# Two transformer layers on eight cores: score loops exchanged, recurrence gates by tanh, and a new order of calls on all engines

**Profile.** The page is one execution under the profiler, slowest core; times in us unless marked ns, Lnnn a source line. Parts: engine busy times, 40 slices in busy tenths (PEclk is TensorE's granted clock), DMA queues, the critical chain, the costliest instruction groups (busy, mean ns, idle before and its releaser), DMA issues.

```text
span 238.8 us, 5395 instructions; the slowest of 8 cores (236.2 to 238.8 us)
## 1 busy us (share of the span) xinstructions
PE 211.6 (89%) x1960; PEld 165.5 (69%) x1960; DVE 178.5 (75%) x377; ACT 159.2 (67%) x426; POOL 93.6 (39%) x109
## 2 busy tenths in 40 slices
PE   0599999999989999986689999997999999979981
PEld 0455978779977798752367776565779797669970
DVE  2458998769666869779776878778849984667983
ACT  2798479989889787488659459785958582312320
POOL 6300106503762044306645246968461551101520
PEclk9999999999999999999979999999999999999998
DMA  5999986999004934608002003320520200000000
GB/s 110 320 327 351 350 261 177 259 307 319 12 0 117 245 128 130 159 1 191 32 0 62 8 0 99 101 66 1 160 107 3 66 3 0 0 3 4 22 3 22
DMA packets 8665, 27.02 MB, mean 113 GB/s; under 512 B 1088, under 2 KB 1856, under 8 KB 8512
## 3 DMA queue, kind: packets, MB, share of 16 engines
q1 hardware_dynamic: 8640, 26.68, 37.2%
HBM read 26.42 MB, written 0.26 MB: 112 GB/s over the span
## 4 chain that ended last, share of the span: by engine, by line
PE 61%; DVE 11%; issue 11%; POOL 6%; ACT 5%; DMA 2%; SPq 1%; DVEq 0%; POOLq 0%; ACTq 0%
PE ps L76 9%; PE ps L78 9%; PE ps L77 9%; PE ps L660 6%; PE ps L1475 5%; PE ps L1491 4%; PE ps L520 3%; PE ps L1019 3%; PE ps L642 3%; DMA columns<-in_columns 2%; PE ps L1457 2%; PE ps L978 2%; DVE x_residual L1708 1%; POOL oss_keys_values_then_gqa L1442 1%; PE ps L296 1%
## 5 line engine op out<-in xcount | busy, mean ns | idle before, releaser
L76 PE MATMUL ps<-xT_parts,oss_weights_then_experts 128*128 128x128 f16 x184 | 31.7, 219 | 0.0
L78 PE MATMUL ps<-xT_parts,oss_weights_then_experts 128*128 128x128 f16 x184 | 31.7, 219 | 0.0
L77 PE MATMUL ps<-xT_parts,oss_weights_then_experts 128*128 128x128 f16 x184 | 31.7, 219 | 0.0
L268 DVE SCALAR_TENSOR_TENSOR oss_weights_then_experts<-staging_ring,oss_weights_then_experts 128x768 f16<-128x768 f32 (+1 forms) x23 | 23.9, 1055 | 2.7 <-ACT oss_weights_then_experts L257 2.7
L286 POOL TENSOR_TENSOR small<-small,neghalf 128x1 f32<-128x1 f32 x12 | 6.7, 560 | 45.4 <-DVE small L281 45.4
L257 ACT ACTIVATE oss_weights_then_experts<-staging_ring 128x768 f16<-128x768 f32 (+1 forms) x23 | 21.0, 931 | 3.0 <-PE ps L660 3.0
L1673 POOL TENSOR_TENSOR retention_then_experts<-gqa_weights,retention_then_experts 128x512 f16<-128x512 f32 (+1 forms) x10 | 10.2, 1022 | 31.7 <-ACT retention_then_experts L1667 31.6
L1708 DVE SCALAR_TENSOR_TENSOR x_residual<-ps,retention_then_experts,x_residual 128x256 f32<-128x256 f32 x34 | 16.4, 483 | 7.0 <-PE ps L78 5.6
L1442 POOL TENSOR_TENSOR oss_keys_values_then_gqa<-oss_keys_values_then_gqa,keys_and_tables 128x1024 f32<-128x1024 f32 x8 | 16.4, 2048 | 12.4 <-DVE keys_and_tables L1437 12.4
L1428 ACT ACTIVATE oss_keys_values_then_gqa<-ps,keys_and_tables 128x256 f32<-128x256 f32 x32 | 17.8, 574 | 2.8 <-DVE keys_and_tables L1417 2.5
L613 POOL TENSOR_TENSOR work<-work,small 128x512 f32<-128x512 f32 x8 | 10.0, 1256 | 23.9 <-DVE small L608 23.9
(11 more groups left out here) (258 smaller groups left out, 696.4 us busy)
## 6 DMA issues: line engine op xcount, KB each, us to landing
staging_ring<-in_piece SPq DMA_DIRECT2D x22, 512.0 KB, 9.7
staging_ring<-in_piece SPq DMA_DIRECT2D x17, 384.0 KB, 3.3
gqa_weights<-in_piece SPq DMA_DIRECT2D x8, 512.0 KB, 8.7
oss_weights_then_experts<-in_piece SPq DMA_DIRECT2D x4, 512.0 KB, 10.1
gqa_weights<-in_ret_weights SPq DMA_DIRECT2D x1, 1024.0 KB, 15.9
x_residual<-in_x SPq DMA_DIRECT2D x2, 128.0 KB, 2.5
ctxT_raw<-in_piece SPq DMA_DIRECT2D x1, 256.0 KB, 5.3
out<-x_residual SPq DMA_DIRECT2D x2, 128.0 KB, 1.7
```

The source lines that it names most:

```text
L76: nc.tensor.matmul(out, a[0], b[0], start=start, stop=False, skip_group_check=True)
L77: nc.tensor.matmul(out, a[0], b[1], start=False, stop=False, skip_group_check=True)
L78: return nc.tensor.matmul(out, a[1], b[0], start=False, stop=stop, skip_group_check=True)
L268: self.nc.vector.scalar_tensor_tensor(out=self.parts[i][1], in0=self.slot(i), scalar=WS if i != CTX else 1.0, in1=self.parts[i][0], op0=AL ...
```

**Starting point.**

| | before |
|---|---|
| time of the slowest core, median of three runs | 240.94 us |
| span of the profiled execution, slowest core (core 2) | 238.8 us |
| spans of the eight cores | 236.2 to 238.8 us |
| TensorE busy | 211.6 us, 89% |
| VectorE busy | 178.5 us, 75% |
| ScalarE busy | 159.2 us, 67% |
| GpSimd busy | 93.6 us, 39% |
| granted TensorE clock, core 2 | 0.990 of full speed |
| DMA | 27.02 MB, mean 113 GB/s |

**Reference program.**

```python
# recurrence
gate_x = sigmoid(block_diagonal_linear(x, ig_w, ig_b))
gate_a = sigmoid(block_diagonal_linear(x, ag_w, ag_b))
log_a = -8.0 * gate_a * softplus(a_param)
a, a_square = exp(log_a), exp(2.0 * log_a)
multiplier = where(first_token, 1.0, sqrt(1.0 - a_square))
h_t = a_t * h_(t-1) + x_t * gate_x_t * multiplier_t
# retention, 16 heads of 16 channels, one chunk of 128 tokens
scores = einsum('bhtd,bhsd,hts->bhts', q, k, mask)
o = scale * einsum('bhts,bhsd->bhtd', scores, v)
```

**Modification.** Retention's score matmuls run through the four tiles in the outer loop and through the two strips of 32 rows in the inner one. The recurrence computes its sigmoids as half of one plus tanh of half the argument, and moves the halves into the constants. Its activation tables are loaded by hand, and the compiler's own loads fall away. The calls of all five engines, and the loads of the weights, stand in a new order.

```diff
     def act_softplus(self, act):
+        act.preload_act_table_set("natural_log_exp_and_others")
...
         nc.scalar.activation(self.lnp, self.mag, ACT.Ln, bias=1.0).then_inc(self.s_act, 1)
+        act.preload_act_table_set("exp_and_others")
...
     def dve_coef(self, dve):
+        nc.vector.tensor_scalar(self.half_bias, self.both_biases, 0.5, None, ALU.mult).then_inc(self.s_coef, 1)
...
-        nc.vector.tensor_scalar(self.coef2, self.pos, -16.0, None, ALU.mult).then_inc(self.s_coef, 1)
-        nc.vector.tensor_scalar(self.coef, self.pos, -8.0, None, ALU.mult).then_inc(self.s_coef, 1)
+        nc.vector.tensor_scalar(self.coef2, self.pos, -8.0, None, ALU.mult).then_inc(self.s_coef, 1)
+        nc.vector.tensor_scalar(self.coef, self.pos, -4.0, None, ALU.mult).then_inc(self.s_coef, 1)
...
-                self.c.nc.scalar.activation(out[:, k, :], self.c.bank(self.GATE_BANKS[gate])[:, k * T:(k + 1) * T], ACT.Sigmoid,
-                                            bias=bias[:, k:k + 1]).then_inc(self.s_act, 1)
+                self.c.nc.scalar.activation(out[:, k, :], self.c.bank(self.GATE_BANKS[gate])[:, k * T:(k + 1) * T], ACT.Tanh, scale=0.5,
+                                            bias=self.half_bias[:, at:at + 1]).then_inc(self.s_act, 1)
...
-            nc.scalar.activation(self.square[:, k, :], self.gate_a[:, k, :], ACT.Exp,
-                                 scale=self.coef2[:, k:k + 1]).then_inc(self.s_act, 1)
+            nc.scalar.activation(self.square[:, k, :], self.gate_a[:, k, :], ACT.Exp, scale=self.coef2[:, k:k + 1],
+                                 bias=self.coef2[:, k:k + 1]).then_inc(self.s_act, 1)
...
-        nc.scalar.activation(flat(self.square), flat(self.square), ACT.Sqrt, bias=1.0).then_inc(self.s_act, 1)
+        act.preload_act_table_set("sqrt_and_others")
+        nc.scalar.activation(flat(self.square), flat(self.square), ACT.Sqrt, scale=0.25, bias=self.c.quarter).then_inc(self.s_act, 1)
+        act.preload_act_table_set("exp_and_others")
...
-        self.c.nc.vector.tensor_tensor(flat(self.xT), flat(self.xT), flat(self.gate_x), ALU.mult).then_inc(self.s_dve, 1)
+        self.c.nc.vector.scalar_tensor_tensor(out=flat(self.xT), in0=flat(self.gate_x), scalar=1.0, in1=flat(self.xT), op0=ALU.add,
+                                              op1=ALU.mult).then_inc(self.s_dve, 1)
...
     def pe_scores(self, pe, b, f):
-        for i in range(2):
-            r = 2 * f + i
-            rows = slice(32 * r, 32 * r + 32)
-            for j in range(4):
+        for j in range(4):
+            for i in range(2):
+                rows = slice(32 * (2 * f + i), 32 * (2 * f + i) + 32)
                 ins = c.nc.tensor.matmul(c.bank(i)[:, j * S:(j + 1) * S], self.qk[rows, 4 + j, :], self.qk[rows, j, :],
                                          start=j == 0, stop=True, skip_group_check=True)
...
     def _(sp):
-        rec.load(sp, 0)
         rec.load(sp, 1)
         c.load_piece(sp, CTX)
         c.load_columns(sp)
+        rec.load(sp, 0)
+        c.load_piece(sp, WK + 1)
         c.load_piece(sp, WK)
-        c.load_piece(sp, WK + 1)
-        c.load_piece(sp, WV)
         c.load_piece(sp, WK + 2)
         c.load_piece(sp, WV + 1)
+        c.load_piece(sp, WV)
...
     def _(pe):
         rec.pe_transpose(pe)
         rec.pe_gates(pe)
+        cross.pe_job(pe, 1)
         cross.pe_job(pe, 0)
-        cross.pe_job(pe, 1)
         cross.pe_job(pe, 2)
...
+        ret.pe_x(pe, 1)
+        ret.pe_values(pe, 1, ffn)
         gqa.pe_transpose_queries(pe, 0)
-        ret.pe_x(pe, 1)
-        gqa.pe_scores(pe, 0)
-        ret.pe_values(pe, 1, ffn)
-        gqa.pe_transpose_queries(pe, 1)
         ret.pe_project(pe, 1, 0)
         ret.pe_project(pe, 1, 1)
+        gqa.pe_scores(pe, 0)
+        ret.pe_scores(pe, 1, 0)
+        gqa.pe_transpose_queries(pe, 1)
+        gqa.pe_queries(pe, 2, ffn)
+        ret.pe_scores(pe, 1, 1)
...
     def _(act):
         rec.act_softplus(act)
+        c.hi(act, WK + 1)
+        c.hi(act, CTX)
         rec.act_xT(act)
-        c.hi(act, CTX)
         c.hi(act, WK)
-        c.hi(act, WK + 1)
-        rec.act_sigmoid(act)
+        rec.act_tanh(act)
         c.hi(act, WK + 2)
         rec.act_decay(act)
         rec.act_root(act)
...
     def _(dve):
+        rec.dve_stats(dve, 1)
         rec.dve_stats(dve, 0)
-        rec.dve_stats(dve, 1)
+        c.norm_apply(dve, 0, 0)
         c.norm_apply(dve, 1, 0)
-        c.norm_apply(dve, 0, 0)
         rec.dve_coef(dve)
+        c.lo(dve, WK + 1)
         c.lo(dve, CTX)
+        rec.dve_gated(dve)
         c.lo(dve, WK)
-        c.lo(dve, WK + 1)
         c.lo(dve, WK + 2)
-        cross.dve_value(dve, 0)
-        rec.dve_gated(dve)
         rec.dve_neg(dve)
```

More of the change, by code:

```diff
@@ L147, in __init__ @@
         self.veps, self.rstd = small.take([P, B], F32), small.take([P, B], F32)
+        self.quarter = small.take([P, 1], F32)
         self.small = small
@@ L325, in __init__ @@
         self.mag, self.lnp, self.pos, self.coef, self.coef2 = (c.small.take([P, KT], F32) for _ in range(5))
+        self.half_bias = c.small.take([P, 2 * KT], F32)
     def load(self, sp, b):
@@ L434, in dve_scan @@
         dve.wait_ge(self.s_act, self.ROOT)
-        nc.vector.memset(first[1], 1.0).then_inc(self.s_dve, 1)
+        nc.vector.memset(first[1], 0.5).then_inc(self.s_dve, 1)
         dve.wait_ge(self.s_dve, 4)
@@ L1750, in _ @@
+        c.load_piece(sp, WQ[2])
+        c.load_piece(sp, WO[0])
+        c.load_piece(sp, FFN_IN + 3)
+        c.load_piece(sp, WO[2])
+        c.load_tables(sp)
+        c.load_piece(sp, FFN_IN + 1)
         c.load_rows(sp)
-        c.load_piece(sp, WQ[2])
-        c.load_piece(sp, WO[3])
-        c.load_piece(sp, FFN_IN)
+        c.load_piece(sp, FFN_IN + 4)
+        c.load_piece(sp, GK_CTX)
+        c.load_piece(sp, FFN_IN + 2)
         ret.load_weights(sp)
-        c.load_piece(sp, FFN_IN + 1)
@@ L1785, in _ @@
-        c.load_piece(sp, MOE + 8)
-        c.load_piece(sp, MOE + 10)
+        c.load_piece(sp, WO[3])
+        c.load_piece(sp, GQ[1])
+        c.load_piece(sp, GQ[3])
+        ret.load_projection(sp, 3)
+        c.load_piece(sp, MOE + 3)
+        c.load_piece(sp, MOE + 4)
+        c.load_piece(sp, MOE)
+        c.load_piece(sp, MOE + 6)
+        c.load_piece(sp, MOE + 2)
+        ret.load_projection(sp, 0)
+        c.load_piece(sp, MOE + 1)
+        c.load_piece(sp, MOE + 9)
+        ret.load_projection(sp, 1)
@@ L1807, in _ @@
         cross.pool_probs(pool, 2)
+        cross.pool_probs(pool, 3)
+        gqa.pool_keys(pool, 0)
+        cross.pool_probs(pool, 4)
+        cross.pool_probs(pool, 5)
+        c.norm_pow(pool, 0, 2)
+        cross.pool_probs(pool, 6)
+        cross.pool_probs(pool, 7)
+        c.norm_pow(pool, 0, 3)
         ret.pool_zero_values(pool, cross)
-        cross.pool_probs(pool, 3)
-        cross.pool_probs(pool, 4)
-        gqa.pool_keys(pool, 0)
         ret.pool_mask(pool)
[L1813 to L1819, removed]
         gqa.pool_keys(pool, 2)
@@ L1824, in _ @@
         gqa.pool_keys(pool, 4)
+        c.norm_pow(pool, 1, 3)
         gqa.pool_rms(pool, 0)
         gqa.pool_rotate(pool, 0)
[L1827 removed]
+        gqa.pool_masks(pool)
+        gqa.pool_rms(pool, 1)
         gqa.pool_rotate(pool, 1)
[L1829 removed]
+        gqa.pool_probs(pool, 0)
+        gqa.pool_rotate(pool, 2)
+        ret.pool_rms(pool, 1)
+        gqa.pool_rotate(pool, 3)
+        c.norm_pow(pool, 1, 4)
         gqa.pool_rms(pool, 2)
[L1831 to L1834, removed]
         gqa.pool_rms(pool, 3)
[L1836 removed]
         gqa.pool_probs(pool, 1)
[L1838 removed]
         gqa.pool_probs(pool, 2)
@@ L1896, in _ @@
         cross.pe_scores(pe, 2)
+        cross.pe_mix(pe, 0)
+        cross.pe_job(pe, 13)
+        cross.pe_project(pe, 0)
+        cross.pe_transpose(pe, 1)
         cross.pe_queries(pe, 4)
-        cross.pe_job(pe, 13)
-        cross.pe_job(pe, 14)
+        gqa.pe_job(pe, 0, cross, ffn)
+        cross.pe_scores(pe, 3)
         cross.pe_job(pe, 15)
[L1901 to L1906, removed]
         cross.pe_mix(pe, 1)
         cross.pe_transpose(pe, 2)
+        cross.pe_queries(pe, 5)
         cross.pe_scores(pe, 4)
+        cross.pe_job(pe, 14)
         cross.pe_project(pe, 1)
@@ L1912, in _ @@
         cross.pe_transpose(pe, 3)
-        cross.pe_queries(pe, 5)
+        cross.pe_queries(pe, 6)
+        cross.pe_scores(pe, 5)
         cross.pe_project(pe, 2)
         cross.pe_mix(pe, 3)
-        cross.pe_scores(pe, 5)
+        cross.pe_queries(pe, 7)
         cross.pe_project(pe, 3)
-        cross.pe_queries(pe, 6)
         cross.pe_transpose(pe, 4)
+        cross.pe_scores(pe, 6)
         gqa.pe_keys(pe, 0)
+        cross.pe_mix(pe, 4)
+        ret.pe_total(pe, cross)
         ffn.pe_x(pe, 0, cross)
+        cross.pe_transpose(pe, 5)
         ffn.pe_side(pe, 0, 0, 0, cross, ret)
+        cross.pe_project(pe, 4)
+        ffn.pe_side(pe, 0, 1, 0, cross, ret)
+        gqa.pe_job(pe, 1, cross, ffn)
```

(126 more changed lines are left out.)

480 lines of the change are left out of this document (200 added, 280 removed).

**Forecast.** TensorE was taken to bound the kernel. From 240.9 us, less 3.0 for score loops, plus 1.4 for the late start, less 0.8 for interleaving, came 238.5 us, with a range of 235.3 to 241.5 us.

**Outcome.** The kernel now needs 2.6% more time.

The changed kernel is slower: median 247.23 us over four runs (245.87, 246.31, 248.15 and 262.20 us), against 240.97 us for four runs of the kernel before (240.83 to 241.16 us). The ratio is 1.0255, with a 95% interval of 1.0229 to 1.0282, so some 6.1 us.

A forecast was written before the change was run, and what follows sets the result against it.

The forecast's parts named there:

- TensorE bounds the kernel: Whole kernel: TensorE sets the time, being busy 23.55 of 24.00 us between 10 and 34 us.
- The exchanged score loops: Retention's four score calls: two row strips in turn halve each from 1.64 to 0.82 us; 3.3 us less, counted 3.0.
- Tanh and the tables by hand: Recurrence on ScalarE: two table loads of 1.28 us go, but TensorE was busy throughout, so almost nothing gained.
- The late start: Start of the kernel: splits ahead of the copy feeding the gates make TensorE's dense work begin about 1.4 us later.
- The new interleaving: 100 to 136 us: retention's sequence 1 moved before a query group may take 0.8 of 7.0 idle us.
- loose stretch: 100 to 136 us, the one stretch behind the start where TensorE was not dense: busy 29.04 of 36.00 us.
- The strongest other side: Score passes do not overlap, new orders make TensorE wait, only the 1.4 us start cost stays: 242.3 us; slower had chance 0.19.

**Why the prediction was wrong.**

The forecast was 238.5 us, faster. The kernel took 247.23 us, slower by 2.55%. The main cause is the new order of calls and loads. With the changed code and everything in the old order, the kernel took 237.20 us, 0.9869 of the time before; with the new order it takes 1.0255 of it. So the order costs 9.3 us, and the code gives 3.2. With the old order kept for all that begins before 100 us (and one call behind it moved), the time was 240.05 us, and with the old order for the first 50 us alone it was 245.37 us (one run): some 5.6 of the 9.3 us come from what begins between 50 and 100 us.

The traces say where the time goes. As a mean of the eight cores, the changed kernel's span is 7.4 us longer than that of the same code in the old order (241.6 against 234.2 us). Of these, 3.1 us are idle time of TensorE from 75 to 100 us, 2.3 its idle time before 34 us, 1.2 its own busy time for the same passes, with more of it at half clock, and 0.8 the stretch behind its last matmul; what is left cancels.

- **TensorE bounds the kernel.** This held. Its busy time fell by 1.1 us and its idle time grew: by the traces, as a mean of the eight cores and up to its last matmul, from 22.2 to 26.2 us. Of the 4.0 us added, 3.3 lie between 75 and 110 us (from 1.6 to 4.9 us, and 4.8 to 5.2 on each single core).

- **The exchanged score loops: four calls at half the time, 3.3 us, counted 3.0.** The mechanism held and the size was too large. Passes of the two strips now start in pairs, 6 to 7 ns apart, and the next pair follows after 105 ns. A call fell from 1.71 to 1.16 us, by 0.55 and not by 0.82, so 2.2 us in all. Two things in the trace keep it from half. The old loops overlapped in part already: most of their passes followed each other after 112 ns, but around the change of strip three pairs started 4 to 6 ns apart. And both calls hold a gap of some 210 ns near their start and a last pass of 270 ns, which pairing does not shorten. The estimate took half of the call from the bare count of strips. The Trainium skill (TensorE: Matmul & The Clock Gate, "The mechanism" under Part 3) says that a weight load overlaps a running matmul only where the two are on different row groups, and that passes on different tiles run at once. The pairs 6 to 7 ns apart agree with it; the gain here is a factor of 1.47 for two strips.

- **Tanh and the tables by hand: almost nothing.** Nothing in the runs speaks against it, but it was not measured alone. All of the changed code gave 3.2 us in the old order. The score calls account for 2.2 (TensorE's busy time, a mean of the cores, fell from 210.4 to 208.2 us); a wait of 1.4 us at 164 us of the kernel before is gone in that run too, and which of the code changes took it away was not tried.

- **The late start: 1.4 us.** The mechanism held. The copy that feeds the gates begins at 11.06 instead of 9.15 us, behind two splits as foreseen. The start is 1.9 us later, and putting the first 13 us back bought 0.8 us (245.51 against 246.31 us by medians, 1.0221 against 1.0255 by ratios, with intervals that overlap), or 1.9 us by the mean span of a core (240.0 against 241.9 us). So the 1.4 us is neither confirmed nor refuted.

- **The new interleaving takes 0.8 us out of the loose stretch.** This is the step that failed. The loose stretch of 100 to 136 us has 6.9 us idle, as before (29.06 us busy of 36, against 29.04). Behind 110 us TensorE's idle time, up to its last matmul and as a mean of the cores, fell from 10.0 to 8.6 us, but with the old order and the changed code it fell further, to 7.8 us, so the order took nothing out there. The prediction looked for what the new order could fill there, and not for what it took away from dense stretches. There it opened waits: on the slowest cores TensorE was idle 2.6 us instead of 0.4 from 34 to 70 us, and 3.4 instead of 1.0 from 70 to 100 us (means of the cores: 1.6 instead of 0.5, and 3.6 instead of 0.9). Sequence 0 ends its cross-attention 8 us later (its last projection began at 73.4 instead of 65.4 us): 4.6 us of that is idle time of TensorE up to there, the late start included, and 3.4 us is busy time, most of it the last two query calls of sequence 1 (1.5 us each), which now stand ahead of it in the list. Its feed-forward and retention follow 8 to 12 us later. Sequence 1's cross-attention, which lay in retention's short waits, is no later (its projection 6 began at 90.5 instead of 91.5 us) and so is used up. Three waits lie bare, 1.65, 1.67 and 1.44 us, at 93, 96 and 105 us. With the old order kept up to 50 us they are all there; with it kept up to 100 us all three are gone, and TensorE was busy 28.29 of 30 us from 70 to 100 us. That the missing work of sequence 1 is what bares them is read from the lists and the traces; no run put those calls back alone.

- **The clock was left out.** On all eight cores the granted clock fell to half, 1.2 GHz, at 92 to 106 us, amid these waits, and stayed there for 3.4 to 6.8 us (the kernel before had such a fall on four of eight cores, for 3.4 us, at 121 us, after waits too). The mean over 88 to 108 us on the slowest core was 0.83. With the waits filled by idle passes, the clock of cores 0 and 1 stayed full there, and the mean span of the cores at full clock was 240.8 us and not 241.9. TensorE's busy time, 209.4 us in the new order and 208.2 us in the old one for the same passes, says about the same: some 1 us is the clock's, and the idle time is the larger part. The Trainium skill (TensorE: Matmul & The Clock Gate, "What's actually happening" under Part 1) says that the clock is gated to 1.2 GHz when the engine has been idle, and goes back to 2.4 GHz with activity; the traces agree in the two levels, 0.5 and 1.0, and in that the falls came amid or behind waits.

- **The loads were not looked at.** Retention's weights were read at about 43 us without a wait, and are read at 49.6 to 52.9 us now, with ScalarE waiting up to 2.0 us on three cores. TensorE waits 1.2 and 1.4 us behind it on two of them, but 1.9 us at the same place on a core whose load was only 0.3 us late. The cores spread over 5.4 us instead of 2.6, and the slowest one sets the time. The mean span of the cores grew by some 4.2 us and the time by 6.1, so some 2 us of it are spread.

- **The strongest other side, 242.3 us.** It named "new interleavings make TensorE wait in places where it did not", which is what came, but it put no price on them beside the late start, and tied them to score passes that do not overlap, which they do. The chance of a slower kernel, 0.19, was too small for a change that reorders five lists at once.

What stays open: how the 5.6 us of 50 to 100 us divide between calls and loads. With the old order of calls up to 100 us and all loads in the new order, the kernel took 254.2 us, with ScalarE idle for 10.8 us for retention's weights, a wait that neither order has by itself. Of what the new order costs behind 100 us, 2.4 us in the kernel whose lists follow the old order up to 100 us and the new one behind, the traces show 1.5 us of longer busy time of TensorE, with 6.8 us per core at half clock instead of 2.1, and 0.8 us behind its last matmul, where five of VectorE's adds end instead of three. How much of the half clock comes from the joint of the two lists, where TensorE waits 2.3 us at 104 us, was not tried. The new order with the old code was not run either, so the code's 3.2 us hold for the old order alone.

**What to carry to other kernels.**

Where queues run hand-set lists, price a new order by the dense stretches that it touches and not only by the loose ones: for each short step that hops between engines (transpose, split, project), ask which independent work stands beside it before and after, and whether that work is now used up earlier. Time the arithmetic in the old order first; here that would have kept 1.3% which the order turned into a loss of 2.55%. Count what stands behind the bounding engine's last instruction too: here it was 0.8 us. The order of the loads and the order of the calls are one decision, since a call that reads a weight early holds its whole engine until the load lands.

**What the runs showed of the hardware.**

- Passes of 32 rows on two row strips in turn: pairs start 6 to 7 ns apart and pairs follow each other after 105 ns. The same 16 float32 passes of 128 columns took 1.16 us, against 1.71 us strip by strip, so two strips gave a factor of 1.47 and not 2. Strip by strip, three pairs of the 16 passes had overlapped already, around the change of strip.
- Waits of 1.4 to 1.7 us, spread over 15 us with short work between them, went with a fall to half the clock on all eight cores. None of them is longer than 1.7 us; where they were filled, the fall at 92 to 109 us did not come on the two cores of the profile that ran at full clock. Such waits do not always bring a fall: in the kernel before, waits of 1.8, 1.2 and 1.9 us between 109 and 120 us stood on core 2, whose clock fell at 121 us, and on core 0, whose clock stayed full.
- In the changed kernel a table load took 1.28 us on ScalarE (at 19.39 us, core 4), and the activation behind it began at 20.69 us, 0.02 us after its end.
